# Graph attention edge loop: transposes one super earlier, and a third row tile moved off GpSimd

### Which function is being tuned?

```python
h = jnp.maximum(_layernorm(x), 0.0)
Qh, Kh, Vh = h @ WQ + bQ, h @ WK + bK, h @ WV + bV          # per node, (n, 8, 8)
Eh = edge_attr @ WE + bE                                    # per edge
score = Kh[src] * Qh[dst] * inv_sqrt_d * Eh
score = jnp.exp(jnp.clip(score.sum(-1, keepdims=True), -5.0, 5.0))
msg = Vh[src] * score
out = x + segment_sum(msg, dst, num_segments=n)
```

### Which lines change?

Three things change. First, TensorE's transposes of a super's features and one-hots, and ScalarE's copies of them, are made during the super before, and VectorE builds one-hots two supers ahead; ScalarE now takes the exponential before those copies. Second, the last tile of slot 1 is no longer gathered by GpSimd either: its 128 rows are fetched half by SP and half by ScalarE, in the later part of the round before, so that each of the two issues 192 rows a round, twelve in every super, instead of 128 rows in thirteen supers. Twelve gathers of GpSimd fall away, one in each of rounds 1 to 12. Third, row numbers are loaded into registers sixteen at a time at multiples of sixteen, and SP loads the window bases of four supers at once (of eight at the start of a round). SP puts half of a super's rows between its two stores.

```diff
-ACT_SLOT, SP_SLOT, ROW_TILE = 14, 12, TILES - 1
-ROWS = 10
+ACT_SLOT, SP_SLOT, SHARED_SLOT, ROW_TILE = 14, 12, 1, TILES - 1
+SHARED = P // 2
+ROWS, LOADED = 12, 16
...
-STORE_LAG = 4
+STORE_LAG = QX
...
-            return [t for t in range(TILES) if k not in (ACT_SLOT, SP_SLOT) or t != ROW_TILE]
+            return [t for t in range(TILES) if k not in (ACT_SLOT, SP_SLOT, SHARED_SLOT) or t != ROW_TILE]
...
-                done = bases[k - STORE_LAG] if k - STORE_LAG in bases else window_bases(sup - STORE_LAG)
-                store_window(sup - STORE_LAG, k % 2, 0, done[0], first)
-                bases[k] = window_bases(sup)
+                if k % QX == 0:
+                    if k - QX in bases:
+                        bases.update(zip(range(k, k + QX), window_bases(sup, QX)))
+                    else:
+                        bases.update(zip(range(k - QX, k + QX), window_bases(sup - QX, 2 * QX)))
+                store_window(sup - STORE_LAG, k % 2, 0, bases[k - STORE_LAG][0], first)
                 load_window(bases[k], k)
-                store_window(sup - STORE_LAG, k % 2, 1, done[1], first)
...
+            def loads_and_rows(i, sup, k, bases, ready, numbers=row_idx_sp, first=0, end=P + SHARED):
+                loads(sup, k, bases, sup == STORE_LAG if first else False)
+                load_numbers(i, k, ready, numbers, first, end)
+                fetch(k, ready, ROWS * k + ROWS // 2)
+                store_window(sup - STORE_LAG, k % 2, 1, bases[k - STORE_LAG][1], False)
+                fetch(k, ready, ROWS * (k + 1))
...
                 with act.Fori(1, NITER - 1) as i:
+                    ready = []
                     for k in range(UNROLL):
-                        turned(UNROLL * i + k, k, True)
-                        nodes = fetch_numbers(i, k)
-                        fetch_rows(act, ACT_SLOT, k, nodes, ROW_PARTS[0], rows_fetched)
-                        weights(UNROLL * i + k - 1, False)
-                        fetch_rows(act, ACT_SLOT, k, nodes, ROW_PARTS[1], rows_fetched)
-                        carry_on(UNROLL * i + k - 1)
-                        fetch_rows(act, ACT_SLOT, k, nodes, ROW_PARTS[2], rows_fetched)
+                        sup = UNROLL * i + k
+                        weights(sup - 1, False)
+                        turned(sup + 1, k + 1, True)
+                        load_numbers(i, k, ready)
+                        fetch(k, ready, 0)
+                        carry_on(sup - 1, 0)
+                        fetch(k, ready, 1)
+                        carry_on(sup - 1, 1)
+                        fetch(k, ready, 2)
...
                     for k in range(UNROLL):
                         sup = UNROLL * i + k
-                        build_onehot(sup, k % HOT, True)
-                        add_x(sup - 2, (k - 2) % UNROLL, i - 1 if k < 2 else i, True)
-                        build_shift(sup - 1, False)
                         before = (k - 1) % UNROLL
                         rounds = i if k == 0 or before < EARLY else i + 1
                         messages(sup - 1, rounds, before, fetches=i)
+                        add_x(sup - 2, (k - 2) % UNROLL, i - 1 if k < 2 else i, True)
+                        build_shift(sup - 1, False)
+                        build_onehot(sup + 2, (k + 2) % HOT, True)
...
                 with pe.Fori(1, NITER - 1) as i:
                     for k in range(UNROLL):
-                        expand(i, k, False)
+                        expand(i, k, True)
+                        turn(i, k + 1, False)
                         sum_messages(UNROLL * i + k - 1, (k - 1) % UNROLL, False)
```

More of the change, by code:

```diff
@@ L73 @@
 HOT = 4
-ACT_SLOT, SP_SLOT, ROW_TILE = 14, 12, TILES - 1
-ROWS = 10
-ROW_TURNS = -(-P // ROWS)
+ACT_SLOT, SP_SLOT, SHARED_SLOT, ROW_TILE = 14, 12, 1, TILES - 1
+SHARED = P // 2
+ROWS, LOADED = 12, 16
+ROW_TURNS, SHARED_TURN = -(-P // ROWS), P // ROWS
 QX = 4
 NITER = NSUPER // UNROLL
-SHORT = NSUPER - UNROLL + 2
+SHORT = NSUPER - UNROLL + 3
 FULL = HALVES * SHORT
 SHORT_EDGE = SHORT * SUPER - OVERLAP
-STORE_LAG = 4
+STORE_LAG = QX
+assert ROWS * UNROLL == P + SHARED and P % LOADED == SHARED % LOADED == 0 and SHARED_TURN < ROW_TURNS < UNROLL
 assert GP * GQ == NGROUP and NITER * UNROLL == NSUPER and 0 < REPEATED < P
@@ L174, in build @@
                    8: 4 * RW, 9: 4 * RW + SLOT, 10: 5 * RW, 11: 5 * RW + SLOT}
-        row_idx, row_idx_sp, end_idx, end_idx_sp = (sb(n, [1, P], I32) for n in ("row_idx", "row_idx_sp", "end_idx", "end_idx_sp"))
+        row_idx, row_idx_sp = (sb(n, [1, P + SHARED], I32) for n in ("row_idx", "row_idx_sp"))
+        end_idx, end_idx_sp = (sb(n, [1, P], I32) for n in ("end_idx", "end_idx_sp"))
         idx_slot = [sb(f"idx_slot{k}", [P, TILES], U32) for k in range(UNROLL)]
@@ L231, in build @@
         row_idx_loaded, rows_fetched, fetch_begun = sem("row_idx_loaded"), sem("rows_fetched"), sem("fetch_begun")
+        shared_idx_loaded, shared_idx_sp_loaded = sem("shared_idx_loaded"), sem("shared_idx_sp_loaded")
+        shared_fetched, sp_shared_fetched = sem("shared_fetched"), sem("sp_shared_fetched")
         end_idx_loaded, end_idx_sp_loaded = sem("end_idx_loaded"), sem("end_idx_sp_loaded")
@@ L303, in looped_tiles, with load_row_idx, row_numbers, fetch_row @@
         def looped_tiles(k):
-            return [t for t in range(TILES) if k not in (ACT_SLOT, SP_SLOT) or t != ROW_TILE]
-        def load_row_idx(eng, first_edge, numbers, loaded):
-            rows = src[bass.ds(first_edge + GROUP, GROUP)].rearrange("(o p g) -> o p g", o=1, g=G)[:, :, G - 1]
+            return [t for t in range(TILES) if k not in (ACT_SLOT, SP_SLOT, SHARED_SLOT) or t != ROW_TILE]
+        def load_row_idx(eng, first_edge, numbers, loaded, rows=slice(0, P)):
+            nodes = src[bass.ds(first_edge + GROUP, GROUP)].rearrange("(o p g) -> o p g", o=1, g=G)[:, rows, G - 1]
             with nc.allow_non_contiguous_dma("the sources of one tile"):
[L309 to L314, removed]
+                eng.dma_start(numbers, nodes).then_inc(loaded, 16)
+        def row_numbers(engine, numbers, row):
+            nodes = nc.values_load_multi_w_load_instructions(
+                numbers[:, row:row + LOADED], engines=(engine,), min_val=0, max_val=N - 1,
                 skip_runtime_bounds_check_because="src holds row numbers of x")[1]
[L317 to L320, removed]
+            return list(enumerate(nodes, row))
+        def fetch_row(eng, slot, row, node, fetched):
+            eng.dma_start(kv[slot][row:row + 1, ROW_TILE, :], kv_table[bass.ds(node, 1), :]).then_inc(fetched, 16)
         block = ctx.enter_context(nc.Block())
@@ L366, in load_window, with window_bases @@
                                  qx_table[bass.ds(base[half], WINDOW), :].rearrange("n (a f) -> n a f", f=F)).then_inc(qx_loaded[k % QX], 16)
-            def window_bases(sup):
-                return nc.values_load_multi_w_load_instructions(
-                    base_i[0:1, bass.ds(HALVES * sup, HALVES)], engines=(mybir.EngineType.SP,), min_val=0, max_val=N - WINDOW,
+            def window_bases(sup, supers):
+                numbers = nc.values_load_multi_w_load_instructions(
+                    base_i[0:1, bass.ds(HALVES * sup, HALVES * supers)], engines=(mybir.EngineType.SP,), min_val=0, max_val=N - WINDOW,
                     skip_runtime_bounds_check_because="clamped to 0 .. N - WINDOW on VectorE")[1]
+                return [numbers[HALVES * n:HALVES * (n + 1)] for n in range(supers)]
             def store_window(sup, s, half, base, first):
@@ L382, in loads, with load_numbers @@
             def loads(sup, k, bases, first=False):
-                done = bases[k - STORE_LAG] if k - STORE_LAG in bases else window_bases(sup - STORE_LAG)
-                store_window(sup - STORE_LAG, k % 2, 0, done[0], first)
-                bases[k] = window_bases(sup)
+                if k % QX == 0:
[4 more added lines that the diff above has]
+                store_window(sup - STORE_LAG, k % 2, 0, bases[k - STORE_LAG][0], first)
                 load_window(bases[k], k)
-                store_window(sup - STORE_LAG, k % 2, 1, done[1], first)
-            def fetch(i, k, numbers=row_idx_sp):
-                if k >= ROW_TURNS:
+            def load_numbers(i, k, ready, numbers=row_idx_sp, first=0, end=P + SHARED):
+                row = max(first, ROWS * k + len(ready))
+                if row >= min(ROWS * (k + 1), end):
                     return
-                if k == 0:
+                if row == 0:
                     sp.wait_ge(sp_idx_loaded, 16 * i)
@@ L397, in fetch, with load_shared_idx @@
                     sp.sem_inc(sp_fetch_begun, 1)
-                fetch_rows(sp, SP_SLOT, k, row_numbers(mybir.EngineType.SP, numbers, k), (0, ROWS), sp_rows_fetched)
+                if row == P:
+                    sp.wait_ge(shared_idx_sp_loaded, 16 * i + 16)
+                    sp.sem_inc(sp_fetch_begun, 1)
```

(146 more changed lines are left out.)

### Where does the old version spend its time?

One profiled execution on the slowest core, in us unless ns is written; L12 is line 12 of the kernel. 1 busy time (PEld: TensorE's weight loads), 2 busy tenths in 40 slices (PEclk: granted clock), 3 DMA queues, 4 the chain that ended last, 5 costly groups with the idle time before them and its releaser, 6 DMA issues.

```text
span 2058.2 us, 43713 instructions
## 1 busy us (share of the span) xinstructions
PE 1546.2 (75%) x9945; PEld 1262.5 (61%) x9945; DVE 1025.4 (50%) x2278; ACT 428.5 (21%) x1154; POOL 1548.5 (75%) x1648
## 2 busy tenths in 40 slices
PE   6987877777777778767867777777777767767766
PEld 4666656666666666656656666666656656656555
DVE  6766644544544445445455444444444444444444
ACT  3332211211212122212122111111111112111111
POOL 7777777777777777777777777777777777777776
PEclk9999987777887777888688787667677786677876
DMA  7654333333333333333333333333333333333332
GB/s 185 161 131 110 102 95 91 97 95 91 96 95 94 94 94 98 90 94 99 89 94 98 90 95 92 94 90 90 90 89 95 89 89 89 94 91 88 95 92 62
DMA packets 243815, 201.05 MB, mean 98 GB/s; under 512 B 133973, under 2 KB 215977, under 8 KB 243499
## 3 DMA queue, kind: packets, MB, share of 16 engines
q0 software_dynamic: 52384, 104.77, 20.4%
q10 hardware_dynamic: 62584, 55.47, 9.2%
q1 hardware_dynamic: 128656, 39.05, 8.0%
HBM read 182.69 MB, written 19.62 MB: 98 GB/s over the span
## 4 chain that ended last, share of the span: by engine, by line
SPq 31%; POOL 30%; issue 20%; PE 7%; DVE 5%; DMA 3%; ACTq 1%; ACT 1%; POOLq 0%; DVEq 0%
POOL acc L483 23%; SPq L320 11%; POOL kv L483 7%; SPq L313 5%; SPq L365 5%; SPq L380 5%; SPq L369 4%; DMA out<-out_win 3%; PE bank_pair L1097 2%; PE wide L1206 1%; PE wide L1215 1%; PE bank_pair L1094 1%; DVE msg L936 1%; ACTq L320 1%; PE wide L1080 1%
## 5 line engine op out<-in xcount | busy, mean ns | idle before, releaser
L483 POOL DMA_INDIRECT acc<-kv_table,idx_slot x1172 | 1106.6, 944 | 357.2 <-issue 354.2
L483 POOL DMA_INDIRECT kv<-kv_table,idx_slot x381 | 359.7, 944 | 116.2 <-issue 115.5
L1206 PE MATMUL wide<-msg,onehot 128*64 128x64 f32 x1664 | 169.2, 257 | 330.2 <-DVE msg L936 317.2
L1206 PEld LDWEIGHTS wide<-msg,onehot 128*64 128x64 f32 x1664 | 138.2, 164 | 373.5 <-issue 320.7
L1156 PE MATMUL bank_pair<-w_edge,attrT 128*128 128x128 f32 x1664 | 328.3, 358 | 0.0
L1156 PEld LDWEIGHTS bank_pair<-w_edge,attrT 128*128 128x128 f32 x1664 | 279.1, 254 | 67.0 <-issue 67.0
L956 DVE TENSOR_TENSOR out_win<-wide,qx_win 128x64 f32<-128x64 f32 x207 | 46.4, 224 | 548.1 <-PE wide L1216 252.5
L1191 PE MATMUL bank_pair<-qx_win,onehotT 128*128 128x128 f32 x1664 | 295.5, 337 | 0.0
L1191 PEld LDWEIGHTS bank_pair<-qx_win,onehotT 128*128 128x128 f32 x1664 | 280.1, 254 | 0.0
L620 ACT COPY carry<-wide 64x64 f32<-64x64 f32 x414 | 85.7, 207 | 621.6 <-PE wide L1208 435.0
L1153 PE MATMUL bank_pair<-b,ones 3*128 3x512 bf16 x208 | 100.7, 484 | 150.9 <-ACT attrT L600 149.1
(11 more groups left out here) (115 smaller groups left out, 1464.8 us busy)
## 6 DMA issues: line engine op xcount, KB each, us to landing
attr<-in_edge_attr ACTq DMA_DIRECT2D x207, 256.0 KB
acc<-kv_table SPq DMA_DIRECT2D x1536, 0.5 KB
acc<-kv_table ACTq DMA_DIRECT2D x1536, 0.5 KB
acc<-kv_table,idx_slot POOLq DMA_INDIRECT x1176, 2.6
qx_win<-qx_table SPq DMA_DIRECT2D x416, 32.0 KB
out<-out_win SPq DMA_DIRECT2D x416, 16.0 KB
kv<-kv_table,idx_slot POOLq DMA_INDIRECT x381
kv_table<-kvq_out SPq DMA_DIRECT2D x10, 560.0 KB
```

Source lines behind the costliest of these rows:

```text
L483: pool.indirect_dma_start(kv[k][:, t, :], None, kv_table, bass.IndirectOffsetOnAxis(idx_slot[k][:, t:t + 1], 0)).then_inc(kv_gathered[k], 16)
L1206: last = nc.tensor.matmul(win_ps[lower, :], onehot[k % HOT][:, g, 0, :], msg[k % 2][:, g, 0, :], start=g == 0, stop=first and g == G - 1)
```

### How long did it take before?

| what | value |
|---|---|
| median of three runs | 2062.99 us (2058.47 to 2063.88) |
| the profiled execution, its own time | 2060.14 us |
| span of its profile | 2058.2 us |
| GpSimd (POOL) busy | 1548.5 us, 75% |
| TensorE (PE) busy | 1546.2 us, 75% |
| VectorE (DVE) busy | 1025.4 us, 50% |
| ScalarE (ACT) busy | 428.5 us, 21% |
| mean granted TensorE clock | 0.787 |
| chain that ended last, largest shares | SP's queue 31%, POOL 30%, issue 20%, PE 7% |

### What was predicted before the run?

The prediction took GpSimd, starting a gather every 1.249 us, to bound the edge loop. Twelve gathers fewer, 15 us, off 2063 gave 2048 us, with a range of 2041 to 2074.

### Did it help?

The edit cost 1.4% of the run time.

The change makes the kernel slower: 2092.44 us, the median of four runs (2080.41 to 2095.34), against 2062.9 us before (four runs, 2058.47 to 2063.88). The ratio is 1.0136, with a 95% interval of 1.0093 to 1.0179. The profiled execution took 2090.56 us. One of the four runs was 10 to 15 us shorter than the others; it left no trace, so why is not shown.

The account below looks back on a forecast made before the run.

Parts of the forecast that it names:

- GpSimd bounds the edge loop: Edge loop: a gather starts every 1.249 us whatever other engines do, so a round of 126 takes 157.4 us.
- Twelve gathers fewer are 15.0 us: GpSimd's gathers: the change takes twelve out, at 1.249 us each, 15.0 us; a super becomes 9.76 us.
- That is the whole gain as long as SP and ScalarE stay under 9.76 us a super: Edge loop: 15.0 us is all the gain, provided SP and ScalarE stay under GpSimd's 9.76 us a super.
- SP still waited some 12 us a round for finished windows, which is its margin: SP's queue before the change: 145.2 us of waits for finished windows in all, some 12 us a round.
- SP's super costs 9.5 us: SP after the change: twelve rows 4.9 us, windows about 3.3, sixteen numbers 1.3 a super, sum 9.5, just under 9.76.
- The slower end, 2095 us by an issue time of 10.0 us a super: SP or ScalarE issuing paces about 190 supers, 0.17 us more in each, giving 2095 us; chance of slower 0.21.
- The turning a super ahead changes nothing: Path from TensorE through ScalarE: shortened by turning features a super ahead, but GpSimd doesn't wait for it; counted as nothing.
- ScalarE, named as close to the same limit: ScalarE's issuing: as many rows as SP beside its copies, so it should stand close to the same limit.

### Why was the prediction wrong?

**What made the kernel slower.** A pass of SP's loop, sixteen supers, went from 144.9 us to 155.6 us, and SP is what the kernel follows. The loop starts late: at 250 us GpSimd had issued 117 gathers, which is some 15 supers on top of the first ten, which need none of these, and VectorE had finished 15 supers in all, so that the work was nearly ten supers behind the gathers. The kernel before made this up, since SP gained 157.4 - 144.9 = 12.5 us on GpSimd in each round; after six rounds, at 1246 us, it had caught up and ended 16 us behind the last gather. The changed kernel gains 125 x 1.249 - 155.6 = 0.5 us a round, never catches up, and ends 62 us behind. 46 us of lag kept, less the 15.8 us by which the last gather came earlier, are the 30 us that it lost. Experiments show it: sixteen rows of SP and one load of numbers left out each round gave 2045.07 us, the same left out on ScalarE 2091.57, and four rows of SP left out inside the loop 2073.17. It is the half tile that made SP's pass longer: with the third row tile back on GpSimd and the rest of the change kept, a pass of SP at its own pace took 128.8 us, so that the half tile with its loads of numbers cost 155.6 - 128.8 = 26.8 us a round.

**GpSimd bounds the edge loop.** The first step, and half true: it bounded the second half. That an engine never waits only says that nothing holds it up; with sixteen slots it could run ten supers ahead. The chain from 1000 to 1165 us, from which the prices of SP were read, ran largely over SP, and that was the sign: there SP, not GpSimd, set the time. In the changed kernel VectorE waits for SP's stores, 349.2 us in all against 184.8 before, and no longer for any gather. (A round of 157.4 us is 9.84 us a super, not 9.83; nothing hangs on it.)

**Twelve gathers fewer are 15.0 us.** Right in size: the last gather starts 15.8 us earlier. With SP relieved of sixteen rows a round the kernel got 13.7 us faster than the one before.

**That is the whole gain as long as SP and ScalarE stay under 9.76 us a super.** This step failed. SP does stay under it, at 155.6 / 16 = 9.72 us. To keep the end where GpSimd puts it, SP has to be far enough below to win back the lag of the start within twelve rounds. At 148.9 us a round, with sixteen rows left out, it was, and the kernel ended 15.8 us behind its last gather; at 153.7, with four left out, it was not, and it ended 41 us behind. Even the 9.5 us a super that the prediction counted, 152 us a round, would have been a gain of only 4 us a round on a lag of nearly ten supers.

**SP still waited some 12 us a round for finished windows, which is its margin.** The 145.2 us of waits were spread over the rounds as if all were alike. In the six passes from 378 to 1246 us there were none of them, and only 14.6 us of waits for its own stores to land. A wait summed over the run hid that the first half had next to no margin.

**SP's super costs 9.5 us.** Right for a plain one, 9.47 us. Left out was what comes once a round: a standstill of 3.24 us where the loop jumps back and 1.16 us for sixteen bases. The standstill is a fixed cost, present before too (3.22 us at 957.55).

**The slower end, 2095 us by an issue time of 10.0 us a super.** The engine was the right one, but that the time was nearly met is luck: the sum took SP to be slower than GpSimd, and 9.72 us a super, still under GpSimd's pace, was enough for 2092.44.

**The turning a super ahead changes nothing.** Right: with the third row tile back on GpSimd and the new order kept the ratio was 1.0006 (0.9997 to 1.0016). And ScalarE, named as close to the same limit, was not what counted. VectorE's waits for its exponential grew from 173.7 to 608.5 us, but with sixteen rows fewer on ScalarE they fell by 69 us and the kernel got no faster, and with four rows fewer on SP inside the loop they rose to 623.7 us and the kernel took 19 us less than the change.

### What carries over to other kernels?

An engine that never waits is not thereby the bound: compare when it finishes with when the kernel ends, and count finished work by stretches. A loop that starts with a lag needs its second engine to be faster than the pace, not as fast. Take the margin of a second engine from the stretch in which it is on the chain, and not from its waits summed over the run. Moving work from an engine that sets the pace late to one that sets it early can lose more than it saves: here 46 us of lag kept for 15.8 us of gathers.

### What did the runs show of the hardware?

Where SP's loop jumps back, it stood still for 2.45 to 3.24 us in the changed kernel. With four row fetches fewer ahead of the loop, and so its first instruction at another place, a second pause of 2.0 to 2.5 us followed each of the ten jumps, and the kernel went from 1.0136 to 1.0230 of the time before without any more work in the loop. The Trainium skill, "Runtime: NRT & Kernel Launch", section "Instruction fetch mechanics", says that instructions are prefetched in blocks, in sequence only, and that a branch taken to a block that isn't at hand has to wait for its fetch. The pauses agree with it, and a second one would fit a loop that begins near the end of a block. That this is the mechanism was not tested further than by moving the code.

SP read sixteen row numbers in 0.97 to 1.51 us in the changed kernel's loop, and ten in 0.96 or 2.09 us in alternate supers of the kernel before. The slow ones of the ten began at a row that is no multiple of four; but the loads of sixteen, which all begin at a multiple of sixteen, differ among themselves too, so that the start decides is not shown.
